# Two edge-attention stages: the order of looked-up rows and partial sums on PE, one sum beside each pair of tiles

## The chip, the cores and the metric

The kernel runs on one core of a Trainium2 chip. The metric is the device time of one execution in microseconds (us), the median of three runs.

## The reference

The program runs a graph network of eight sub-layers on 3125 nodes of 256 features and 50000 edges, four of them graph layers and four of them expert layers. The change touches the code of two of the graph layers, layer 2 ("relation") and layer 3 ("attributes"). Both are attention over edges, with a softmax over the edges that share a node. Of layer 3, what matters is:

```
qe = q[s] * SCALE + edge_attr @ Wq_rpe + bq_rpe
ke = k[t] + edge_attr @ Wk_rpe + bk_rpe
compat = einsum('ehd,ehd->eh', qe, ke)
attn = segment_softmax(compat, s, n)
out = segment_sum(v[t] * attn[..., None], s)
```

Layer 2 has the same shape with 4 heads of 64 features. There a key gets a share of a vector that belongs to the type of the edge, and the sum runs over edges with the same `dst`.

## The kernel before, in words

`tile_attention` handles the edges in tiles of 128 edges that are sorted by their node. The core works through 416 tiles in 26 groups of 16 (`size` is 16, `pairs` is 8). Layer 2 calls it with `kind == "relation"` (tiles named L2g_edges), layer 3 with `"attributes"` (L3g_edges). A third caller, layer 0, uses `"additive"` (L0g_edges), which takes other branches.

Per group of 16 tiles the five engines work as follows. They are joined by semaphores alone, and each runs its own list in the order in which it is written.

- POOL gathers one row per edge from a table (L1667), four gathers to a wait, into one of two buffers. A buffer is free once the sums of the group before last have been taken (`summed`).
- PE looks up each tile's own rows by one-hot matmuls into `look_ps`, two tiles at a time (`look_unit`, lines 1801 to 1813). `look_ps` has two buffers, so the look-up of pair u waits until DVE has used pair u - 2 (`used`).
- DVE turns a pair into scores in `score_pairs`. `key_of` (L1964, L1965) adds to the keys, `times_query` (L1971) multiplies by the looked-up queries and releases `used`, and `sum_by_head` (L1975) reduces to one number per head. The reduction of a pair comes one pair later.
- After the eighth pair come the running maxima along the tiles, in a chain of small steps between PE and DVE. This part is called the tail of the group here, and the part before it the loop.
- ACT takes the exponentials and, in the relation stage, weighs the values of the tiles (L1767). In the attributes stage DVE weighs them (`weigh_pair`, L2017).
- The weighted values of the group before (`past`) are summed on PE by one matmul per tile, `sums` (L1832), into `sum_ps`, which has two buffers in the relation stage and three in the attributes stage. `add` on DVE (L2003) adds each result to the totals of its block of nodes. A sum waits until the add of two or three tiles earlier is done.

The 16 sums and adds of the past group are spread over the present group. Before the change, PE's list in the loop is: look-ups of pairs 0 and 1, sums 0 and 1, look-up 2, sums 2 and 3, look-up 3, sums 4 and 5, look-up 4, sums 6 and 7, look-ups 5, 6 and 7. Sums 8 to 15 come in the tail. DVE's list has adds 0 to 7 in pairs 1 to 4, one in front of the reduction and one behind `times_query`. Adds 8 to 15 stand in the tail.

Of the kernel before, what the change touches and what calls it, by code (L numbers as in the profile page):

```python
# [139 lines left out]
class Program:  # L140
# [1418 lines left out]
    def tile_attention(self, name, e, kind, heads, dim, table, acc, lookup, size, extra=None):  # L1559
# [19 lines left out]
        links_n = 2 * size  # L1579
        tail = 8  # L1580
        pairs = size // 2
        units = 1 if additive else pairs
        ahead = 2
        rows_ring = 1 if additive else 2
# [4 lines left out]
        with stack:  # L1589
# [182 lines left out]
            def _(pe):  # L1772
# [44 lines left out]
                def sums(n, h, some):  # L1817
                    for k in some:
                        if not isinstance(n, int) or size * n + k >= banks:
                            pe.wait_ge(added, size * n + k - banks + 1)  # L1820
                        if k % 8 == 0:
                            pe.wait_ge(hot_ready, eights * n + k // 8 + 1)
                        if attributes:
                            if k % 2 == 0:
                                pe.wait_ge(weighed_pairs, pairs * n + k // 2 + 1)
                        elif not additive:
                            pe.wait_ge(weighed_tiles, heads * (size * n + k + 1))
                        elif k % 4 < 3:
                            pe.wait_ge(weighed_tiles, heads * (size // 4 * 3 * n + k // 4 * 3 + k % 4 + 1))
                        else:  # L1830
                            pe.wait_ge(weighed_fourths, size // 4 * n + k // 4 + 1)
                        nc.tensor.matmul(sum_ps[k % banks][:], hot[:, k, :], other[h][:, k, 0:cell],  # L1832
                                         start=True, stop=True).then_inc(summed, 1)
# [13 lines left out]
                def group(i, h, n, warm, last):  # L1847
                    had = warm or h > 0
                    past, past_h = n - 1, 1 - h
                    if additive:  # L1850
                        look_all(n, had)
                        if had:
                            sums(past, past_h, range(size - tail))
                    else:
                        block_of = None
                        for u in range(ahead):
                            if u % 4 == 0:
                                block_of = blocks_of(n, 2 * u)
                            look_unit(n, h, u, had, block_of)
                        for u in range(pairs):  # L1860
                            if had and 2 * u < size - tail:
                                sums(past, past_h, (2 * u, 2 * u + 1))
                            on = u + ahead
                            if on < pairs:
                                if on % 4 == 0:
                                    block_of = blocks_of(n, 2 * on)
                                look_unit(n, h, on, had, block_of)
                    pe.wait_ge(scored, n + 1)
                    pe.sem_inc(passed, 1)
                    for b in range(sets):  # L1870
                        ins = nc.tensor.transpose(turned_ps[b], floor[:].rearrange("p h g -> p (h g)")[:, rows * b:rows * (b + 1)],
                                                  self.ident[:])
                    ins.then_inc(turned, 1)
                    if attributes and not last:
                        turn_attributes(i + h, 1 - h)
                    if had:
                        sums(past, past_h, range(size - tail, size - tail + 2))
                    pe.wait_ge(chosen if attributes else scanned, n + 1)
                    pe.sem_inc(passed, 1)
                    if attributes:  # L1880
                        for b in range(sets):
                            ins = nc.tensor.matmul(ends_ps, head_of[:, b, :], spread[:, b].rearrange("p k g -> p (k g)"),
                                                   start=(b == 0), stop=(b == sets - 1))
                    else:
                        for k, slot in enumerate((0, SLOT - 1)):
                            at = rows * k
                            ins = nc.tensor.matmul(ends_ps[:, at:at + rows], most[:, 0, slot:slot + 1],
                                                   self.ident[0:rows, 0:rows], start=True, stop=True)
                    ins.then_inc(ends_out, 1)
                    if had:  # L1890
                        sums(past, past_h, range(size - tail + 2, size - tail + 4))
                    pe.wait_ge(lined, n + 1)
                    pe.sem_inc(passed, 1)
                    if attributes:
                        for b in range(sets):
                            ins = nc.tensor.matmul(carries_ps[:, b, :], row_of_head[:, b, :], line_most[:, 0, :],
                                                   start=True, stop=True)
                    else:
                        line_of = line_most[:].rearrange("a h k -> a (h k)")
                        for k in range(2):  # L1900
                            ins = nc.tensor.matmul(carry_ps[0][:, k:k + 1], line_of[:, k::2], ones[:, 0:1],
                                                   start=True, stop=True)
                    ins.then_inc(carried, 1)
                    if had:
                        sums(past, past_h, range(size - tail + 4, size))
                    pe.wait_ge(topped, sets * (n + 1))
                    pe.sem_inc(passed, 1)
                    for b in range(sets):
                        ins = nc.tensor.transpose(back_ps[:, rows * b:rows * (b + 1)], top[:, b, :], self.ident[0:rows, 0:rows])
                    ins.then_inc(returned, 1)  # L1910
                    if had:
                        pe.wait_ge(factored, n)
                        pe.sem_inc(passed, 1)
                        nc.tensor.matmul(factor_ps, at_last[:], (factors if attributes else factor)[:], start=True, stop=False)
                        nc.tensor.matmul(factor_ps, not_last[0:1, :], ones[:], start=False, stop=True).then_inc(factor_out, 1)
# [4 lines left out]
            def _(dve):  # L1920
# [52 lines left out]
                def sum_by_head(n, u):  # L1973
                    dve.wait_ge(used, units * n + u + 1)
                    return nc.vector.tensor_reduce(score[:, :, 2 * u:2 * u + 2].rearrange("p h j -> p j h"),  # L1975
                                                   product[:, u % 2].rearrange("p j (h d) -> p j h d", h=heads), AX.X, ALU.add)
# [21 lines left out]
                def add(n, k, block_of):  # L1998
                    dve.wait_ge(summed, size * n + k + 1)
                    if size * n + k > 0:  # L2000
                        dve.wait_ge(added, size * n + k)
                    here = acc[:, bass.ds(block_of[k % 8], 1), :]
                    tt(here, here, sum_ps[k % banks][:].unsqueeze(1), ALU.add).then_inc(added, 1)  # L2003
# [39 lines left out]
                def score_pairs(i, h, n, had):  # L2043
                    past = n - 1
                    if had:
                        block_of = blocks_of(past, 0)
                    for u in range(pairs):
                        key_made = key_of(i, h, n, u)
                        if had and 1 <= u <= 4:
                            add(past, 2 * u - 2, block_of)  # L2050
                        if had and attributes:
                            weigh_pair(past, 1 - h, u)
                        if u > 0:
                            reduced[u - 1] = own.fire(sum_by_head(n, u - 1))
                        times_query(u, key_made)
                        if had and 1 <= u <= 4:
                            add(past, 2 * u - 1, block_of)
                    dve.wait_ge(flags_in[h], 16 * flag_dmas * (i + 1))
                    if had:
                        mark_last(h)  # L2060
                    own.since(reduced[pairs - 2])
                    sum_by_head(n, pairs - 1).then_inc(scored, 1)

                def mark_last(h):
                    own.fire(ts(at_last[:], self.places[0:lanes, :], joins[h][:, 1:2], None, ALU.is_equal))
# [107 lines left out]
                for k in range(size):  # L2173
                    if k % 8 == 0:
                        block_of = blocks_of(count - 1, k)
# [1544 lines left out]
```

## Time and profile before

| what | value |
| --- | --- |
| median of three runs | 6780.05 us (6776.12 to 6780.55) |
| the profiled execution's own time | 6780.17 us |
| its span, first to last instruction | 6778.5 us |
| mean granted TensorE clock | 0.777 of full speed |
| PE, DVE, ACT, POOL busy | 4177.7, 3476.5, 1796.1, 3166.3 us |
| relation stage, 3742.4 to 4539.0 us | 796.6 us, clock 0.79 |
| attributes stage, 5687.0 to 6445.0 us | 758.0 us, clock 0.91 |

The median is within 0.2 us of the profiled execution. The stages run one after another, so a stage that becomes longer by some amount makes the program longer by the same amount. Within a stage the engines overlap, and their busy shares alone don't tell which one sets the pace. For that one follows the order of instructions through one group.

### The profile page before, as it was taken

Reading aid. Unit: us, or ns where it says so; the run is one execution under the profiler, and the core shown is the slowest. Engines: PE = TensorE matmul, PEld = TensorE weight load, DVE = VectorE, ACT = ScalarE, POOL = GpSimd, SP = SyncE. Lnnn points to the kernel's source line nnn. Section 1 sums busy time; section 2 is a strip of 40 time slices with the busy share of each in tenths; the row PEclk is TensorE's granted clock in tenths of the full one; section 3 lists DMA queues with packets and bytes.
Section 4 is the critical chain, followed back from the end, with each engine's and each line's share of the span. In section 5 each row is a group of like instructions: output and inputs, shape, how many; then the busy total and the mean of one; then the engine's idle time right before and its main releaser. Section 6 shows DMA issues by size and latency. Waiting matters only on the chain. (4 is left out here: it accounts for less than half of the span.)

```text
span 6778.5 us, 73150 instructions
## 1 busy us (share of the span) xinstructions
PE 4177.7 (62%) x19320; PEld 3158.0 (47%) x19320; DVE 3476.5 (51%) x9078; ACT 1796.1 (26%) x5509; POOL 3166.3 (47%) x2990
## 2 busy tenths in 40 slices
PE   3444366617727764444984788863199806888865
PEld 3344244416614433443763455533188703666554
DVE  7685266631134444464223788864211125888833
ACT  2120255502200002111111677761122201232211
POOL 0382477525447760574760445420477323555400
PEclk9999677758956556566997778776599958999877
DMA  2212344305623330111112656530266534555400
GB/s 76 84 63 69 100 129 130 87 21 169 186 74 103 103 90 4 18 20 29 25 17 82 179 171 190 171 118 19 68 191 201 158 77 117 147 144 145 113 11 25
DMA packets 438985, 664.87 MB, mean 98 GB/s; under 512 B 177069, under 2 KB 310418, under 8 KB 436295
## 3 DMA queue, kind: packets, MB, share of 16 engines
q0 software_dynamic: 153952, 354.45, 20.0%
q1 hardware_dynamic: 263834, 287.63, 13.4%
q10 hardware_dynamic: 20800, 18.09, 0.9%
q8 instruction: 173, 2.83, 0.2%
q14 instruction: 226, 1.85, 0.1%
HBM read 598.14 MB, written 61.67 MB: 97 GB/s over the span
## 5 line engine op out<-in xcount | busy, mean ns | idle before, releaser
L1667 POOL DMA_INDIRECT L2g_edges_other<-L2g_table,L2g_edges_picks x416 | 396.4, 953 | 558.7 <-PE L2g_edges_sum_ps L1832 227.8
L1667 POOL DMA_INDIRECT L3g_edges_other<-L3g_table,L3g_edges_picks x416 | 426.9, 1026 | 434.9 <-PE L3g_edges_sum_ps L1832 173.0
L1667 POOL DMA_INDIRECT L0g_edges_other<-L0g_other,L0g_edges_picks x416 | 429.6, 1033 | 237.8 <-issue 114.6
L1488 PE MATMUL L1g_edges_sum_ps<-L1g_edges_other,L1g_edges_hot 128*125 128x257 f32 x832 | 390.1, 621 | 187.5 <-DMA L1g_edges_other<-L1g_rows,L1g_edges_picks 107.3
L1464 POOL DMA_INDIRECT L1g_edges_other<-L1g_rows,L1g_edges_picks x416 | 406.0, 976 | 195.8 <-issue 111.5
L1767 ACT ACTIVATE L2g_edges_other<-L2g_edges_other 128x64 f32<-128x64 f32 x1664 | 402.3, 333 | 0.1
L875 POOL DMA_INDIRECT L1f_gat_edges_other<-L1f_gat_other,L1f_gat_edges_record x256 | 257.0, 1004 | 309.6 <-DMA L1f_gat_edges_record<-gate_records 228.8
L1488 PEld LDWEIGHTS L1g_edges_sum_ps<-L1g_edges_other,L1g_edges_hot 128*125 128x125 f32 x832 | 222.9, 295 | 354.5 <-DMA L1g_edges_other<-L1g_rows,L1g_edges_picks 205.5
L1832 PE MATMUL L2g_edges_sum_ps<-L2g_edges_other,L2g_edges_hot 128*125 128x260 f32 x832 | 339.3, 540 | 12.3 <-ACT L2g_edges_other L1767 6.6
L1522 DVE TENSOR_TENSOR L1g_sums<-L1g_sums,L1g_edges_sum_ps 125x257 f32 x416 | 176.0, 423 | 299.1 <-PE L1g_edges_sum_ps L1488 290.1
L1832 PE MATMUL L0g_edges_sum_ps<-L0g_edges_other,L0g_edges_hot 128*125 128x264 f32 x832 | 292.8, 496 | 55.6 <-DVE all_XT L2003 38.1
L1767 ACT ACTIVATE L0g_edges_other<-L0g_edges_other 128x64 f32<-128x64 f32 x1248 | 299.2, 333 | 0.1
L1832 PE MATMUL L3g_edges_sum_ps<-L3g_edges_other,L3g_edges_hot 128*125 128x272 f32 x832 | 274.5, 459 | 37.4 <-DVE all_XT L2003 24.6
L1801 PE MATMUL L3g_edges_look_ps<-L3g_rpe,L3g_edges_attr_t 128*128 128x256 f32 x832 | 280.5, 420 | 23.4 <-DVE L3g_edges_product L1971 22.3
L576 POOL DMA_INDIRECT src_records<-L1f_experts_src_record,L1f_experts_src_place x204 | 259.2, 1271 | 74.8 <-issue 74.5
L547 POOL DMA_INDIRECT gate_records<-place_src_gate_pairs,place_src_gate_place x176 | 236.1, 1341 | 61.2 <-issue 57.9
L576 POOL DMA_INDIRECT src_records<-experts_tiles_src_record,_experts_tiles_src_place x196 | 231.9, 1183 | 59.7 <-issue 59.1
L1832 PEld LDWEIGHTS L0g_edges_sum_ps<-L0g_edges_other,L0g_edges_hot 128*125 128x125 f32 x832 | 176.0, 234 | 149.9 <-DVE all_XT L2003 110.3
L2003 DVE TENSOR_TENSOR all_XT<-all_XT,L0g_edges_sum_ps 125x264 f32 x416 | 178.5, 429 | 128.0 <-PE L0g_edges_sum_ps L1832 92.9
L3037 PE MATMUL L2f_experts_tiles_up<-L2f_experts_tiles_xt,L2f_experts_tiles_w1s 128*128 128x256 f32 x1088 | 242.0, 381 | 2.4 <-DVEq L3132 1.2
L3049 PE MATMUL L2f_experts_tiles_down<-L2f_experts_tiles_w2s,L2f_experts_tiles_hid 128*128 128x256 f32 x1088 | 241.5, 380 | 0.0
L1811 PE MATMUL L2g_edges_look_ps<-all_X,L2g_edges_hot_t 125*128 x832 | 177.2, 296 | 92.4 <-DVE L2g_edges_kinds L1954 59.4
(911 smaller groups left out, 10262.8 us busy)
## 6 DMA issues: line engine op xcount, KB each, us to landing
L2f_experts_tiles_w1s<-in_L_ffn_W SPq DMA_DIRECT2D x34, 1024.0 KB
L2f_experts_tiles_w2s<-in_L_ffn_W SPq DMA_DIRECT2D x34, 1024.0 KB
L0f_experts_tiles_w1s<-in_L_ffn_W SPq DMA_DIRECT2D x34, 512.0 KB
L0f_experts_tiles_w2s<-in_L_ffn_W SPq DMA_DIRECT2D x34, 512.0 KB, 4.3
L2g_edges_kinds<-to_dst_types SPq DMA_DIRECT2D x26, 512.0 KB
L0g_edges_hot_t<-to_dst_local_rows SPq DMA_DIRECT2D x13, 1000.0 KB
L2g_edges_hot_t<-to_dst_local_rows SPq DMA_DIRECT2D x26, 500.0 KB
L3g_edges_hot_t<-to_src_local_rows SPq DMA_DIRECT2D x26, 500.0 KB
```

Of the source, the lines that this page charges most:

```text
L547: pool.indirect_dma_start(self.gate_records, bass.IndirectOffsetOnAxis(ap=place[:, c:c + 1], axis=0), pairs[:, c, :], None).then_inc(self. ...
L576: pool.indirect_dma_start(self.src_records, bass.IndirectOffsetOnAxis(ap=place[:, c:c + 1], axis=0), record[:, c, :], None).then_inc(self. ...
L875: pool.indirect_dma_start(other[h][:, k, :], None, other_table, bass.IndirectOffsetOnAxis(ap=other_index[h](k), axis=0)).then_inc(gathered ...
L1464: pool.indirect_dma_start(other[h][:, k, 0:width], None, table, bass.IndirectOffsetOnAxis(ap=picks[h][:, k:k + 1], axis=0)).then_inc(gathe ...
L1488: nc.tensor.matmul(sum_ps[k % 4][:], hot[h][:, k, :], other[h][:, k, :], start=True, stop=True)\
L1667: pool.indirect_dma_start(other[h][:, k, 0:rows_w], None, table, bass.IndirectOffsetOnAxis(ap=picks[h][:, k:k + 1], axis=0)).then_inc(gath ...
L1767: nc.scalar.activation(other[h][:, k, at_j], other[h][:, k, at_j], ACT.Copy, scale=other[h][:, k, width + j:width + j + 1]).then_inc(weigh ...
L1801: nc.tensor.matmul(to[:, j, :], attr_t[h][:, k // 4, :], extra[:, k % 4, :], start=True, stop=False)
L1832: nc.tensor.matmul(sum_ps[k % banks][:], hot[:, k, :], other[h][:, k, 0:cell], start=True, stop=True).then_inc(summed, 1)
L2003: tt(here, here, sum_ps[k % banks][:].unsqueeze(1), ALU.add).then_inc(added, 1)
L3037: ins = nc.tensor.matmul(up[m % 4][:, 0:SLOTS], w1s[h][:, c, 128 * m:128 * (m + 1)], xt[h][:, c, :], start=(c == 0), stop=(c == KC - 1))
L3049: ins = nc.tensor.matmul(down[k][:, 0:D], hid[h][:, m, 128 * k:128 * (k + 1)], w2s[h][:, m, :], start=(m == 0), stop=(m == hc - 1))
```

## The change

On PE the loop now has the look-up two pairs ahead in front of one sum per pair: look-ups 0 and 1, look-up 2, sum 0, look-up 3, sum 1, and so on to look-up 7, sum 5, and then sums 6, 7 and 8. Sum 9 alone stands where sums 8 and 9 stood. On DVE one add per pair stands in front of the reduction, add u - 1 in pair u, and add 7 follows the last reduction. No instruction is added or removed, and the additive kind keeps its order.

```diff
+        while_turned = 1 if additive else 2
...
                         for u in range(pairs):
-                            if had and 2 * u < size - tail:
-                                sums(past, past_h, (2 * u, 2 * u + 1))
                             on = u + ahead
                             if on < pairs:
                                 if on % 4 == 0:
                                     block_of = blocks_of(n, 2 * on)
                                 look_unit(n, h, on, had, block_of)
+                            if had:
+                                sums(past, past_h, (u,))
+                        if had:
+                            sums(past, past_h, (pairs,))
...
                     if had:
-                        sums(past, past_h, range(size - tail, size - tail + 2))
+                        sums(past, past_h, range(size - tail + while_turned - 1, size - tail + 2))
...
                         key_made = key_of(i, h, n, u)
-                        if had and 1 <= u <= 4:
-                            add(past, 2 * u - 2, block_of)
+                        if had and u > 0:
+                            add(past, u - 1, block_of)
                         if had and attributes:
                             weigh_pair(past, 1 - h, u)
                         if u > 0:
                             reduced[u - 1] = own.fire(sum_by_head(n, u - 1))
                         times_query(u, key_made)
-                        if had and 1 <= u <= 4:
-                            add(past, 2 * u - 1, block_of)
                     dve.wait_ge(flags_in[h], 16 * flag_dmas * (i + 1))
                     if had:
                         mark_last(h)
                     own.since(reduced[pairs - 2])
                     sum_by_head(n, pairs - 1).then_inc(scored, 1)
+                    if had:
+                        add(past, pairs - 1, block_of)
```

## Rows read from the trace of the kernel before

**Rows 1.** The page's first line.

```profile
span 6778.5 us, 73150 instructions
```

**Rows 2.** Windows of 25 relation loops: one loop, and the sum over all.

```profile
core 0: us, PE busy (x) PEld busy (x) DVE busy (x) ACT busy (x) POOL busy (x), PEclk, DMA share, GB/s
...
4102.40:4120.00 17.60, 13.11 (x86) 8.10 (x84) 17.55 (x35) 17.57 (x70) 11.54 (x13) 0.94 0.83 266
...
sum 460.10, PE 341.59 PEld 210.20 DVE 442.30 ACT 459.06 POOL 256.04; mean PE 13.66 PEld 8.41 DVE 17.69 ACT 18.36 POOL 10.24
```

**Rows 3.** Windows of 25 attributes loops: one loop, and the sum over all.

```profile
5999.10:6015.70 16.60, 12.65 (x81) 9.53 (x79) 16.17 (x42) 6.08 (x16) 11.59 (x12) 1.00 0.76 190
...
sum 419.90, PE 326.85 PEld 246.28 DVE 404.31 ACT 148.81 POOL 279.43; mean PE 13.07 PEld 9.85 DVE 16.17 ACT 5.95 POOL 11.18
```

**Rows 4.** Timeline of DVE, one relation loop: start, us, what, [idle before].

```profile
4103.14 0.69 DVE L1971 TENSOR_TENSOR L2g_edges_product<-L2g_edges_product,L2g_edges_look_ps 128x512 f32<-128x512 f32 x1
...
4111.71 0.42 DVE L2003 TENSOR_TENSOR all_XT<-all_XT,L2g_edges_sum_ps 125x260 f32 x1
4112.05 0.69 DVE L1975 TENSOR_REDUCE L2g_edges_score<-L2g_edges_product 128x8 f32<-128x512 f32 x1
4112.64 0.68 DVE L1971 TENSOR_TENSOR L2g_edges_product<-L2g_edges_product,L2g_edges_look_ps 128x512 f32<-128x512 f32 x1
...
4116.55 0.68 DVE L1971 TENSOR_TENSOR L2g_edges_product<-L2g_edges_product,L2g_edges_look_ps 128x512 f32<-128x512 f32 x1
```

**Rows 5.** Timeline of PE, the same relation loop and its end.

```profile
4104.41 0.38 PE L1811 MATMUL L2g_edges_look_ps<-all_X,L2g_edges_hot_t 125*128 x2
...
4105.59 1.45 PE L1832 MATMUL L2g_edges_sum_ps<-L2g_edges_other,L2g_edges_hot 128*125 128x260 f32 x4
...
4120.14 0.40 PE L1871 MATMUL L2g_edges_turn_ps<-all_ident,L2g_edges_score 128*64 128x128 f32 x1 [3.26 <-DVE L2g_edges_score L1975]
```

**Rows 6.** Timeline of DVE, one attributes loop.

```profile
6000.11 0.41 DVE L1971 TENSOR_TENSOR L3g_edges_product<-L3g_edges_product,L3g_edges_look_ps 128x256 f32<-128x256 f32 x1
...
6001.17 0.44 DVE L2003 TENSOR_TENSOR all_XT<-all_XT,L3g_edges_sum_ps 125x272 f32 x1 [0.32 <-PE L3g_edges_sum_ps L1832]
...
6008.38 0.69 DVE L2017 TENSOR_TENSOR L3g_edges_other<-L3g_edges_other 128x512 f32<-128x512 f32 x1
6008.98 0.42 DVE L1975 TENSOR_REDUCE L3g_edges_score<-L3g_edges_product 128x32 f32<-128x256 f32 x1
6009.31 0.42 DVE L1971 TENSOR_TENSOR L3g_edges_product<-L3g_edges_product,L3g_edges_look_ps 128x256 f32<-128x256 f32 x1
...
6012.83 0.42 DVE L1971 TENSOR_TENSOR L3g_edges_product<-L3g_edges_product,L3g_edges_look_ps 128x256 f32<-128x256 f32 x1
```

**Rows 7.** Timeline of PE, the same attributes loop.

```profile
6000.33 1.15 PE L1832 MATMUL L3g_edges_sum_ps<-L3g_edges_other,L3g_edges_hot 128*125 128x272 f32 x4 [0.66 <-DVE L3g_edges_other L2017]
...
6005.77 0.59 PE L1801 MATMUL L3g_edges_look_ps<-L3g_rpe,L3g_edges_attr_t 128*128 128x256 f32 x2
...
6007.03 1.13 PE L1832 MATMUL L3g_edges_sum_ps<-L3g_edges_other,L3g_edges_hot 128*125 128x272 f32 x4
...
6009.87 0.67 PE L1801 MATMUL L3g_edges_look_ps<-L3g_rpe,L3g_edges_attr_t 128*128 128x256 f32 x2 [0.45 <-DVE L3g_edges_product L1971]
```

**Rows 8.** Windows: the first relation loop, and a stretch within a later group.

```profile
3740.40:3757.50 17.10, 14.09 (x71) 7.68 (x71) 15.27 (x25) 0.00 (x0) 9.59 (x11) 0.50 0.75 235
...
4041.00:4045.00 4.00, 4.00 (x18) 2.51 (x17) 2.29 (x4) 4.00 (x19) 2.81 (x3) 0.50 0.83 248
```

**Rows 9.** Timeline of PE in that later stretch, relation stage.

```profile
4041.46 0.61 PE L1811 MATMUL L2g_edges_look_ps<-all_X,L2g_edges_hot_t 125*128 x2
...
4043.40 2.09 PE L1832 MATMUL L2g_edges_sum_ps<-L2g_edges_other,L2g_edges_hot 128*125 128x260 f32 x4
```

**Rows 10.** Timeline of DVE in the same stretch.

```profile
4044.78 0.42 DVE L2003 TENSOR_TENSOR all_XT<-all_XT,L2g_edges_sum_ps 125x260 f32 x1 [0.58 <-PE L2g_edges_sum_ps L1832]
```

**Rows 11.** Timeline of PE, attributes stage, start of a group.

```profile
6026.54 1.17 PE L1801 MATMUL L3g_edges_look_ps<-L3g_rpe,L3g_edges_attr_t 128*128 128x256 f32 x2
...
6027.82 1.17 PE L1801 MATMUL L3g_edges_look_ps<-L3g_rpe,L3g_edges_attr_t 128*128 128x256 f32 x2
```

## The prediction, made before the changed kernel was run

> **What bounds the kernel now.** I read the page first. PE, DVE and POOL are each busy for about half of the span or more, which names no bound. The span of 6778.5 us [rows 1] is the sum of stages that run one after another. The diff touches two of them, so I read the timeline of one group in each, engine by engine, and then windows over all loops.
>
> In the relation stage a shown loop lasts 17.60 us and DVE is busy in 17.55 of them [rows 2]. DVE's operations stand back to back there. The same holds in the attributes stage, 16.17 of 16.60 us [rows 3]. The loop is DVE's. PE has pauses in it, and waits 3.26 us for the last scores at its end [rows 5]. Over all 25 loops that carry sums of a past group the mean is 460.1 / 25 = 18.40 us for relation and 419.9 / 25 = 16.80 us for attributes [rows 2, 3].
>
> **The change part by part.** No instruction is added or taken away, so nothing is to be priced but order and waits. What counts is which chain each order closes.
>
> Before, add k of the past group never waits long: PE had both sums of a pair ahead of the next look-up. A look-up of pair u + 2 waits for `times_query` of pair u, and what it feeds is needed only by the key of pair u + 2. DVE has the whole of pair u + 1 to cover it.
>
> After, PE's list is look-up u + 2, then sum u. DVE's list in pair u + 1 is key, add u, (weigh), reduction of pair u, `times_query` of pair u + 1. Add u waits for sum u. Sum u stands behind look-up u + 2. Look-up u + 2 waits for `times_query` of pair u, which has just ended. DVE runs its list in order, so the reduction and the next `times_query` are queued behind add u. Only the key of pair u + 1 lies beside PE's work. So each pair becomes a closed ring through both engines, and the two-pair lead of the look-up buffers is lost. This goes for u = 0 to 5, six rings per group. Sum 6 has no look-up ahead of it, and it and sum 7 wait only for adds already done, so pair 7 is DVE's own again.
>
> The ring in the relation stage, at the high clock, by steps:
> - `times_query`, its end, then PE's start: 0.68 us for the operation [rows 4] and 0.15 for the release. The release is 6009.87 - 6009.31 - 0.41 = 0.15 [rows 6, 7]
> - look-up of a pair, from its start to the sum's start: 4105.59 - 4104.41 = 1.18 [rows 5]
> - start of a sum to start of its add, where DVE stood waiting: 6001.17 - 6000.33 = 0.84 [rows 6, 7]
> - add to reduction 4112.05 - 4111.71 = 0.34, and reduction to `times_query` 0.59 [rows 4]
>
> The sum is 3.78 us. DVE's own work for such a pair is an add of 0.34, the reduction of 0.59 and two operations of about 0.60 each, together 2.13. The ring is the longer by 1.65 us.
>
> At the low clock the look-up takes 4043.40 - 4041.46 = 1.94 us [rows 9], and sum to add 4044.78 - 4043.40 = 1.38 [rows 9, 10], in a stretch whose granted clock is 0.50, which is the 1.2 GHz level [rows 8]. The ring is then 0.68 + 0.15 + 1.94 + 1.38 + 0.34 + 0.59 = 5.08 us.
>
> Six rings take the place of the stretch between `times_query` of pair 0 and that of pair 6, which is 4116.55 - 4103.14 = 13.41 us now [rows 4]. Pair 7 gets one add of 0.34. The new loop is 17.60 - 13.41 + 0.34 + 6 rings = 4.53 us + 6 rings: 27.2 us at the high clock, 35.0 at the low one. Against the mean of 18.40 that is 8.8 or 16.6 us more per group.
>
> The ring in the attributes stage has the weighing in it too. `times_query` to PE's start is 6009.87 - 6009.31 = 0.56, the look-up 6007.03 - 6005.77 = 1.26 [rows 6, 7], sum to add 0.84, the add 0.34, weighing to reduction 6008.98 - 6008.38 = 0.60, reduction to `times_query` 0.33 [rows 6]. High clock: 3.93 us. Low clock: each half of a look-up takes 6027.82 - 6026.54 = 1.28 [rows 11], so 2.56 for the pair, and sum to add 1.38 as above, together 5.77 us. The stretch replaced is 6012.83 - 6000.11 = 12.72 [rows 6]. New loop: 16.60 - 12.72 + 0.34 + 6 rings = 4.22 us + 6 rings: 27.8 or 38.8 us, against 16.80. That is 11.0 or 22.0 us more.
>
> The tail loses sum 8, behind which DVE's second step there waits, and gains add 7, 0.34 us. I put it at zero: the two are of one size. The gathers are released later in the loop, since sums 3 and 7 come later. POOL is busy for 256 / 25 = 10.2 us of a relation loop of 18.4 and 11.2 of an attributes loop [rows 2, 3], and the group grows by more than the release is put off, so the next keys do not wait for them. ACT's weighing, busy for 18.36 of 18.40 us [rows 2], fits in the longer loop. If that cover failed, DVE would wait for gathers, at the most for POOL's 10.2 us of a relation loop, 256 us over the 25 groups. SP's queue is not moved.
>
> **Which clock.** The ring lets PE rest: at the high clock it works 2.0 of 3.8 us in relation, from the start of the look-up to that of the add, and 2.1 of 3.9 in attributes. The trace shows a fall after a rest of 3.26 us [rows 5], and the first relation loop, which has look-ups and no sums, stays at 0.50 from end to end, though PE is busy in 14.09 of its 17.10 us [rows 8]. A loop of rings has PE resting more than that loop, which is the nearest row, so I take one ring in six at the high clock for relation. The attributes loops stand nearer to the high clock, 1.00 against 0.94 in the shown ones [rows 2, 3], so there I take three of six, halfway between the ends.
> - relation: 4.53 + 5 x 5.08 + 3.78 = 33.7 us, 15.3 more, times 25 groups: 383 us
> - attributes: 4.22 + 3 x 3.93 + 3 x 5.77 = 33.3 us, 16.5 more, times 25: 413 us
>
> The sum is 796 us. The profiled execution took 6780.17 us, beside a span of 6778.5, and the median is 6780.05, so both give the same start: 6780 + 796 = 7576 us.
>
> The Trainium skill (TensorE: Matmul & The Clock Gate, section HAM oscillation) tells of a matmul kernel whose bursts of about 2 us stand between waits of 3 to 5 us, and which starts every burst at the low clock. The pause of 3.26 us in this trace agrees with it. Who takes only pauses of that size for harmful keeps the high clock in the rings, whose pauses are 1.8 us, and gets the 7275 us of the first rival.
>
> **The rivals.**
> - The ring is there and PE keeps the high clock. For it speaks that the loops now run at 0.94 and 1.00 [rows 2, 3] with pauses of half a microsecond. Against it, the pauses become 1.8 us in every ring. It gives 25 x 8.8 + 25 x 11.0 = 495 us more: 7275 us.
> - All rings run at the low clock, in both stages. For it speaks the first relation loop [rows 8]. Against it, the attributes loops reach the high clock easily [rows 3]. It gives 25 x 16.6 + 25 x 22.0 = 965 us more: 7745 us.
> - Faster: the even spread fills PE's pause of 3.26 us, PE enters the tail at the high clock and sum 8 is out of it. Relation would then have its DVE-bound loop of 17.60 - 0.34 = 17.3 in place of 18.4 us, attributes 16.3 in place of 16.8, and some 1 us per tail: 25 x (1.1 + 0.5 + 2) = 90 us less, 6690 us. It decides if the ring is no longer than DVE's own 2.13 us for the pair. By the rows it is 3.78, so PE's look-up would have to be free.
> - No change: the sums go ahead of the look-ups after all, since both only share an engine. Then the loop stays DVE's, 6780 us. PE's list is in written order in every loop I read, which speaks against it.
>
> **How the numbers follow.** Forecast 0.62, high clock 0.14, all low 0.19, faster 0.03, no change 0.02. The range is from 7290 to 7750 us: it takes in the low-clock end and nearly reaches the high-clock one, leaving out the side where the ring doesn't close. All ring cases are slower, so slower by over 0.2% has 0.95, within 0.2% (14 us, about what a measurement of this kernel can tell from no change) 0.02, faster 0.03.
>
> **What would show it.** In the changed trace the add in pairs 1 to 6 has idle time of DVE in front of it, put down to PE's sum, of about 1.7 us and more, and look-ups have idle time put down to DVE's `times_query` in all of pairs 2 to 7. The distance from one `times_query` to the next is near 3.8 us at the high clock and 5.1 or 5.8 at the low one. Loops are some 33 us long, tails stay near their length, the granted clock of the relation stage falls from 0.79 toward 0.55. The additive stage doesn't move. The prediction is wrong if the add finds its sum ready, if the clock holds, or if a gather comes late enough for a key to wait.

## The result: 7602.66 us after 6780.30, and what the profile shows

The changed kernel takes 7602.66 us in the median of four runs (7599.27 to 7614.64), beside 6780.30 us for the kernel before (6776.12 to 6783.65). The ratio is 1.122, with an interval of 1.1203 to 1.1236. The forecast was 7576 us, in a range from 7290 to 7750. The page of the profiled execution begins:

```profile
span 7600.3 us, 73150 instructions
## 1 busy us (share of the span) xinstructions
PE 4579.0 (60%) x19320; PEld 3322.0 (44%) x19320; DVE 3501.9 (46%) x9078; ACT 1798.4 (24%) x5509; POOL 3178.8 (42%) x2990
```

The span is 821.8 us longer [rows 1], with the same number of instructions. DVE is busy for as long as before within 1%, so its share falls. PE is busy 401 us more with the same matmuls, since more of them run at the low clock.

The windows over the 25 loops answer to [rows 2, 3]. The first fence has one relation loop and the sum over all, one attributes loop and the sum over all, and then the sums over 24 relation tails and over 24 attributes tails, all of the changed kernel:

```profile
core 0: us, PE busy (x) PEld busy (x) DVE busy (x) ACT busy (x) POOL busy (x), PEclk, DMA share, GB/s
4227.60:4262.80 35.20, 23.34 (x88) 11.93 (x86) 17.88 (x34) 19.59 (x74) 7.93 (x9) 0.54 0.32 92
...
sum 860.30, PE 560.86 PEld 288.45 DVE 445.81 ACT 503.10 POOL 201.94; mean PE 22.43 PEld 11.54 DVE 17.83 ACT 20.12 POOL 8.08
...
6351.40:6382.60 31.20, 19.10 (x88) 12.68 (x87) 16.30 (x42) 3.34 (x10) 7.17 (x8) 0.82 0.28 68
...
sum 783.70, PE 469.44 PEld 304.55 DVE 405.80 ACT 110.16 POOL 191.82; mean PE 18.78 PEld 12.18 DVE 16.23 ACT 4.41 POOL 7.67
...
sum 287.70, PE 269.32 PEld 160.92 DVE 200.15 ACT 62.29 POOL 189.68; mean PE 11.22 PEld 6.71 DVE 8.34 ACT 2.60 POOL 7.90
...
sum 331.90, PE 300.49 PEld 213.92 DVE 231.19 ACT 98.53 POOL 196.69; mean PE 12.52 PEld 8.91 DVE 9.63 ACT 4.11 POOL 8.20
```

The same sums over the tails of the kernel before, relation and then attributes:

```profile
sum 283.50, PE 274.19 PEld 169.24 DVE 193.65 ACT 100.83 POOL 109.71; mean PE 11.42 PEld 7.05 DVE 8.07 ACT 4.20 POOL 4.57
...
sum 285.30, PE 255.85 PEld 181.69 DVE 219.97 ACT 60.81 POOL 116.92; mean PE 10.66 PEld 7.57 DVE 9.17 ACT 2.53 POOL 4.87
```

| mean us | before | forecast | after | groups | us in all |
| --- | --- | --- | --- | --- | --- |
| relation loop | 18.40 | 33.7 | 860.3 / 25 = 34.4 | 25 | +400 |
| attributes loop | 16.80 | 33.3 | 783.7 / 25 = 31.3 | 25 | +364 |
| relation tail | 11.81 | 11.8 | 287.7 / 24 = 12.0 | 24 | +4 |
| attributes tail | 11.89 | 11.9 | 331.9 / 24 = 13.8 | 24 | +47 |

These make 815 of the 822 us. DVE is busy for 17.8 of the 34.4 us of a relation loop, where it was busy for nearly all of one.

The ring (the closed chain of waits through both engines) is to be seen in DVE's timeline, here one ring of a relation loop, from one `times_query` to the next, answering to [rows 4]:

```profile
4233.64 0.68 DVE L1974 TENSOR_TENSOR L2g_edges_product<-L2g_edges_product,L2g_edges_look_ps 128x512 f32<-128x512 f32 x1
4234.24 0.68 DVE L1968 TENSOR_TENSOR L2g_edges_product<-L2g_edges_other,L2g_edges_look_ps 128x512 f32<-128x512 f32 x1
4237.77 0.43 DVE L2006 TENSOR_TENSOR all_XT<-all_XT,L2g_edges_sum_ps 125x260 f32 x1 [2.86 <-PE L2g_edges_sum_ps L1833]
4238.12 0.68 DVE L1978 TENSOR_REDUCE L2g_edges_score<-L2g_edges_product 128x8 f32<-128x512 f32 x1
4238.71 0.68 DVE L1974 TENSOR_TENSOR L2g_edges_product<-L2g_edges_product,L2g_edges_look_ps 128x512 f32<-128x512 f32 x1
```

DVE's code stands three lines lower in the changed kernel: `times_query` is L1974 and `add` L2006. From one `times_query` to the next is 5.07 us, and 2.86 of them are the wait of the add for its sum. PE's timeline of the same ring shows the other side, answering to [rows 9]:

```profile
4234.46 0.61 PE L1812 MATMUL L2g_edges_look_ps<-all_X,L2g_edges_hot_t 125*128 x2 [1.90 <-DVE L2g_edges_product L1974]
...
4236.40 1.23 PE L1833 MATMUL L2g_edges_sum_ps<-L2g_edges_other,L2g_edges_hot 128*125 128x260 f32 x2
4239.53 0.60 PE L1812 MATMUL L2g_edges_look_ps<-all_X,L2g_edges_hot_t 125*128 x2 [1.90 <-DVE L2g_edges_product L1974]
```

PE starts its look-up 0.14 us after `times_query` ended, takes 1.94 us to the sum, and the sum reaches DVE 1.37 us later. Then PE has nothing to do for 1.90 us. Both engines wait for one another in turn.

In an attributes loop the ring shows both clocks, answering to [rows 6]. DVE's timeline:

```profile
6356.55 0.41 DVE L1974 TENSOR_TENSOR L3g_edges_product<-L3g_edges_product,L3g_edges_look_ps 128x256 f32<-128x256 f32 x1
...
6360.54 0.41 DVE L1974 TENSOR_TENSOR L3g_edges_product<-L3g_edges_product,L3g_edges_look_ps 128x256 f32<-128x256 f32 x1
...
6369.24 0.41 DVE L1974 TENSOR_TENSOR L3g_edges_product<-L3g_edges_product,L3g_edges_look_ps 128x256 f32<-128x256 f32 x1
...
6373.54 0.44 DVE L2006 TENSOR_TENSOR all_XT<-all_XT,L3g_edges_sum_ps 125x272 f32 x1 [3.56 <-PE L3g_edges_sum_ps L1833]
...
6374.83 0.41 DVE L1974 TENSOR_TENSOR L3g_edges_product<-L3g_edges_product,L3g_edges_look_ps 128x256 f32<-128x256 f32 x1
```

The first ring shown takes 3.99 us, the last one shown 5.59. PE's timeline has the look-ups of these two:

```profile
6357.10 0.67 PE L1802 MATMUL L3g_edges_look_ps<-L3g_rpe,L3g_edges_attr_t 128*128 128x256 f32 x2 [1.99 <-DVE L3g_edges_product L1974]
...
6369.80 1.19 PE L1802 MATMUL L3g_edges_look_ps<-L3g_rpe,L3g_edges_attr_t 128*128 128x256 f32 x2 [1.99 <-DVE L3g_edges_product L1974]
...
6372.38 1.01 PE L1833 MATMUL L3g_edges_sum_ps<-L3g_edges_other,L3g_edges_hot 128*125 128x272 f32 x2
```

The second of them takes 6372.38 - 6369.80 = 2.58 us to the sum, as at 1.2 GHz [rows 11], where the high clock takes 1.26 [rows 7]. PE's rest in front of them is 1.99 us in both.

### The profile page after: what moved, and what is told of

It is laid out like the page before. It is cut to its first block and busy times, and to the rows that moved or that the text cites. A ratio compares the mean times of both kernels' runs of the same rounds, so it can differ in the third digit from the quotient of the medians.

```text
span 7600.3 us, 73150 instructions
## 1 busy us (share of the span) xinstructions
PE 4579.0 (60%) x19320; PEld 3322.0 (44%) x19320; DVE 3501.9 (46%) x9078; ACT 1798.4 (24%) x5509; POOL 3178.8 (42%) x2990
## 3 DMA queue, kind: packets, MB, share of 16 engines
q1 hardware_dynamic: 263834, 287.63, 12.2%
## 5 line engine op out<-in xcount | busy, mean ns | idle before, releaser
L1668 POOL DMA_INDIRECT L2g_edges_other<-L2g_table,L2g_edges_picks x416 | 422.5, 1016 | 922.1 <-issue 490.6
L1668 POOL DMA_INDIRECT L3g_edges_other<-L3g_table,L3g_edges_picks x416 | 419.0, 1007 | 841.3 <-issue 449.8
L1802 PE MATMUL L3g_edges_look_ps<-L3g_rpe,L3g_edges_attr_t 128*128 128x256 f32 x832 | 335.8, 491 | 253.1 <-DVE L3g_edges_product L1974 251.8
L1833 PE MATMUL L2g_edges_sum_ps<-L2g_edges_other,L2g_edges_hot 128*125 128x260 f32 x832 | 434.2, 658 | 32.6 <-DVE all_XT L2006 25.6
L1812 PE MATMUL L2g_edges_look_ps<-all_X,L2g_edges_hot_t 125*128 x832 | 238.1, 386 | 306.2 <-DVE L2g_edges_product L1974 246.1
L2006 DVE TENSOR_TENSOR all_XT<-all_XT,L2g_edges_sum_ps 125x260 f32 x416 | 174.7, 420 | 466.0 <-PE L2g_edges_sum_ps L1833 459.1
L1488 PEld LDWEIGHTS L1g_edges_sum_ps<-L1g_edges_other,L1g_edges_hot 128*125 128x125 f32 x832 | 223.8, 296 | 354.6 <-DMA L1g_edges_other<-L1g_rows,L1g_edges_picks 210.1
L1833 PE MATMUL L3g_edges_sum_ps<-L3g_edges_other,L3g_edges_hot 128*125 128x272 f32 x832 | 373.2, 588 | 4.4 <-DVE all_XT L2006 2.9
L2006 DVE TENSOR_TENSOR all_XT<-all_XT,L3g_edges_sum_ps 125x272 f32 x416 | 181.3, 436 | 414.1 <-PE L3g_edges_sum_ps L1833 401.6
L1802 PEld LDWEIGHTS L3g_edges_look_ps<-L3g_rpe,L3g_edges_attr_t 128*128 128x128 f32 x832 | 151.6, 228 | 323.6 <-issue 322.3
L1725 ACT ACTIVATE L3g_edges_hot<-all_places,L3g_to_src_local 128x125 f32<-128x125 f32 x416 | 125.9, 385 | 671.8 <-PE L3g_edges_sum_ps L1833 671.8
L1833 PEld LDWEIGHTS L2g_edges_sum_ps<-L2g_edges_other,L2g_edges_hot 128*125 128x125 f32 x832 | 206.8, 296 | 127.0 <-DVE all_XT L2006 84.7
```

The source lines that it names most:

```text
L1488: nc.tensor.matmul(sum_ps[k % 4][:], hot[h][:, k, :], other[h][:, k, :], start=True, stop=True)\
L1668: pool.indirect_dma_start(other[h][:, k, 0:rows_w], None, table, bass.IndirectOffsetOnAxis(ap=picks[h][:, k:k + 1], axis=0)).then_inc(gath ...
L1802: nc.tensor.matmul(to[:, j, :], attr_t[h][:, k // 4, :], extra[:, k % 4, :], start=True, stop=False)
L1812: nc.tensor.matmul(to[:, j, 0:width], hot_t[h][:, k, :], here, start=(p == 0), stop=(p == 2))
```

## The experiments

All stages but the two are left as they are in each, and the kernel before was timed beside them. Nine kernels were run.

**Open the ring on PE.** Label a_sum_first.

```diff
+                            if had:
+                                sums(past, past_h, (u,))
                             on = u + ahead
                             if on < pairs:
                                 ...
                                 look_unit(n, h, on, had, block_of)
-                            if had:
-                                sums(past, past_h, (u,))
```

> As the changed kernel, but on PE sum u stands in front of look-up u + 2 and not behind it; DVE's list is untouched. Ring theory: the add in pair u + 1 then waits for a sum that stands behind look-up u + 1, one pair further back, so the ring opens, DVE stands back to back again in the loops and the six long idle times in front of the add (2.85 us in relation, 1.97 to 3.56 us in attributes) are gone. Relation loops 17.3 to 18.5 us, attributes loops 16.3 to 17.0 us, whole program 6680 to 6800 us. Rival, that one sum per pair costs by itself (PE switches between look-up and sum twice as often, one add per pair holds DVE up): the time stays above 7200 us. Rival, that the later release of the gathers costs: idle time of DVE in front of the keys that is put down to gathers, and a time between the two.

Measured: 6814.22 us beside 6771.43, ratio 1.0061 (1.0049 to 1.0073). The relation loops are 467.2 / 25 = 18.7 us, 0.2 more than expected, the attributes loops 419.3 / 25 = 16.8. DVE's timeline in a relation loop at the high clock:

```profile
3957.67 0.42 DVE L2006 TENSOR_TENSOR all_XT<-all_XT,L2g_edges_sum_ps 125x260 f32 x1
3958.01 0.68 DVE L1978 TENSOR_REDUCE L2g_edges_score<-L2g_edges_product 128x8 f32<-128x512 f32 x1
3958.60 0.68 DVE L1974 TENSOR_TENSOR L2g_edges_product<-L2g_edges_product,L2g_edges_look_ps 128x512 f32<-128x512 f32 x1
3959.20 0.68 DVE L1968 TENSOR_TENSOR L2g_edges_product<-L2g_edges_other,L2g_edges_look_ps 128x512 f32<-128x512 f32 x1
3959.79 0.42 DVE L2006 TENSOR_TENSOR all_XT<-all_XT,L2g_edges_sum_ps 125x260 f32 x1
```

The add finds its sum ready and the pair takes 2.12 us. Exchanging two calls in PE's list gives back nearly all of the loss. So neither one sum per pair nor one add per pair makes it. The rest, some 40 us, puts the time just over the expected range. Most of it sits in the attributes tails, 315.0 / 24 = 13.1 us, 30 us more in all than before, which e_eight_in_tail takes up. The relation stage has 15 us more, in loops and tails together.

**Open the ring on DVE.** Label c_add_behind.

```diff
-                        if had and u > 0:
-                            add(past, u - 1, block_of)
                         ...
                         times_query(u, key_made)
+                        if had and u > 0:
+                            add(past, u - 1, block_of)
```

> As the changed kernel, PE's list untouched (look-up in front of the sum), but on DVE the add in pair u stands behind times_query and not in front of the reduction. Ring theory: sum u, which stands behind look-up u + 2, is then needed only after times_query of pair u + 1, so the ring spans two pairs: at the high clock 0.83 + 1.18 + 0.84 = 2.85 us from times_query to the add, then 0.34 + 0.60 + 0.59 to the times_query two pairs on, 4.4 us for two pairs against 4.26 us of DVE's own work. The loops fall back to 17.5 to 19.5 us (relation) and 16.5 to 18.5 us (attributes), the program to 6740 to 6880 us. Rival, that PE's order alone makes the loss (look-ups delayed by sums that wait for adds): it stays above 7200 us.

Measured: 6857.09 us beside 6771.43, ratio 1.0128 (1.0113 to 1.0143). The loops are 477.9 / 25 = 19.1 and 437.9 / 25 = 17.5 us, the attributes tails 315.9 / 24 = 13.2. PE's order is that of the changed kernel, and still the loss is gone but for a tenth. So PE's order alone costs 1.3% at the most. It needs an add ahead of `times_query` to close the ring.

**One stage alone.** Label b_attr_only. The order goes by `attributes`: the relation stage keeps two sums in front of the look-up and its adds in pairs 1 to 4, the attributes stage has the change.

```diff
-                            if had:
-                                sums(past, past_h, (u,))
+                            if had and attributes:
+                                sums(past, past_h, (u,))
```

> The attributes stage has the changed order, the relation stage the order of before. Ring theory: the two stages add up and don't touch each other. The traces show 411 us more for the attributes stage's loops and tails and 404 us for relation, so this one takes 6780 + 411 = 7191 us, and up to 7225 us. Rival, that one stage's loss hides or makes some of the other's (clock carried on, heat or power): over 30 us away from 7191.

Measured: 7182.50 us beside 6771.43, ratio 1.0607 (1.0589 to 1.0626), against 7191 expected. It is 411 us more than the kernel before timed beside it, as much as loops and tails of this stage had gained in the changed kernel. The two stages add up.

**Half a look-up out of the ring.** Label h_half.

```diff
                     for j in range(2):
+                        if j == 1 and between:
+                            between()
                         k, to = 2 * u + j, look_ps[u % 2]
...
-                                look_unit(n, h, on, had, block_of)
-                            if had:
-                                sums(past, past_h, (u,))
+                                look_unit(n, h, on, had, block_of, (lambda: sums(past, past_h, (u,))) if had else None)
+                            elif had:
+                                sums(past, past_h, (u,))
```

> The changed kernel, but sum u stands between the two tiles of look-up u + 2, behind the first and in front of the second. Ring theory: half a look-up leaves the ring, 0.97 us at the low clock and 0.59 at the high one in relation, 1.28 and 0.63 in attributes. With six rings a relation loop falls from 34.4 to 28.6 us or less (24 where the clock rises too), an attributes loop from 31.4 to 24.5 to 27.5, program 7200 to 7370 us. Rival, that the place of the sum against the look-up's last matmul is all or nothing: the loops stay near 34 and 31 us, or fall back to 18 and 17.

Measured: 7263.05 us beside 6775.55, ratio 1.0714 (1.0691 to 1.0736). The loops are 713.5 / 25 = 28.5 us, as expected, and 602.0 / 25 = 24.1 us, just under the expected 24.5 to 27.5. DVE's timeline, relation:

```profile
3816.00 0.68 DVE L1978 TENSOR_TENSOR L2g_edges_product<-L2g_edges_product,L2g_edges_look_ps 128x512 f32<-128x512 f32 x1
...
3819.16 0.42 DVE L2010 TENSOR_TENSOR all_XT<-all_XT,L2g_edges_sum_ps 125x260 f32 x1 [1.88 <-PE L2g_edges_sum_ps L1837]
...
3820.10 0.68 DVE L1978 TENSOR_TENSOR L2g_edges_product<-L2g_edges_product,L2g_edges_look_ps 128x512 f32<-128x512 f32 x1
```

The ring is 4.10 us, 0.97 less than 5.07, which is half a look-up of 1.94. Six times 0.97 is 5.8 us, and the relation loop is 34.4 - 28.5 = 5.9 us shorter: what stands in front of the sum is paid in full, six times per group. In attributes the clock rose as well, to 0.97 and more in every loop, so the 7.2 us there are not the half look-up alone.

**The clock's share.** Label d_fill12.

```diff
                             if had:
                                 sums(past, past_h, (u,))
+                            if had and u < pairs - ahead:
+                                fill(12)
...
+                def fill(count):
+                    for _ in range(count):
+                        nc.tensor.matmul(factor_room[:, 256:512], self.identb[0:128, 0:NP],
+                                         self.hi_wide[:, 0:16, :].rearrange("p a b -> p (a b)"),
+                                         start=True, stop=True)
```

> The changed kernel with 12 extra bf16 matmuls of 256 columns into an unused part of PSUM behind each sum of pairs 0 to 5, where PE rests 1.9 to 2.0 us; the output is as before. Ring theory with the clock as its second term: the extra work fills PE's pause (some 1.3 us at the high clock), the clock stays at 2.4 GHz and the ring is 3.8 us in relation in place of 5.07 and 3.95 in attributes in place of 4.0 to 5.6. Relation loops 27 to 29 us in place of 34.4, attributes loops 27.5 to 29 in place of 31.4, attributes tails 12 to 13.5 in place of 13.8, program 7270 to 7380 us. Rival, that the ring's length is latency and not clock: no gain, or a loss where the extra work at the low clock (2.6 us) overruns the pause, 7600 to 7800 us.

Measured: 7340.58 us beside 6771.43, ratio 1.0838 (1.0822 to 1.0854), 262 us less than the changed kernel, with more work on PE. The loops are 700.9 / 25 = 28.0 and 700.8 / 25 = 28.0 us. PE's timeline in a relation ring:

```profile
3817.84 0.70 PE L1833 MATMUL L2g_edges_sum_ps<-L2g_edges_other,L2g_edges_hot 128*125 128x260 f32 x2
3818.38 1.47 PE L1838 MATMUL L2g_edges_factor_ps<-all_hi_wide,all_identb 128*125 128x256 bf16 x12
3820.45 0.43 PE L1812 MATMUL L2g_edges_look_ps<-all_X,L2g_edges_hot_t 125*128 x2 [0.59 <-DVE L2g_edges_product L1982]
```

The ring is 3.86 us from one `times_query` to the next and PE rests 0.59 us of it. The granted clock is 0.86 to 1.00 in the relation loops and 0.97 to 1.00 in the attributes loops, where the changed kernel had 0.50 to 0.60 and 0.74 to 0.89. So the loss has two terms: the ring at the high clock, and what the low clock adds to it.

**The tail.** Label e_eight_in_tail: a_sum_first with sum 8 where it was before.

```diff
-        while_turned = 1 if additive else 2
+        while_turned = 1
...
-                        if had:
-                            sums(past, past_h, (pairs,))
```

> As a_sum_first (sum u in front of look-up u + 2), but sum 8 stays in the tail with sum 9 and is not moved into the end of the loop. In a_sum_first the loops are as long as before, while the attributes tails are 13.1 us in place of 11.9 with the granted clock in them at 0.72 in place of 0.82, and PE rests 1.26 us behind sum 9. Clock theory: without sum 8 PE works too little in the first half of the tail, the clock falls and sums 12 to 15 and the next look-ups run at 1.2 GHz. With sum 8 back the attributes tails are 11.8 to 12.2 us and the program takes 6760 to 6795 us. Rival, that ACT's later one-hot build (it waits for sum 7) or the later gathers make the tail long: the tails stay at 13 us and the program at 6800 to 6830 us.

Measured: 6783.14 us beside 6775.55, ratio 1.0005 (0.9993 to 1.0017). The attributes tails are 287.5 / 24 = 12.0 us again. In a_sum_first a tail of an attributes group looks like this on PE:

```profile
6023.25 0.62 PE L1833 MATMUL L3g_edges_sum_ps<-L3g_edges_other,L3g_edges_hot 128*125 128x272 f32 x2
6025.14 0.28 PE L1885 MATMUL L3g_edges_turn_ps<-L3g_edges_spread,L3g_edges_head_of 128*16 128x32 f32 x4 [1.26 <-DVE L3g_edges_spread L2102]
...
6027.97 3.99 PE L1833 MATMUL L3g_edges_sum_ps<-L3g_edges_other,L3g_edges_hot 128*125 128x272 f32 x8
```

and in e_eight_in_tail like this:

```profile
5748.47 2.00 PE L1833 MATMUL L3g_edges_sum_ps<-L3g_edges_other,L3g_edges_hot 128*125 128x272 f32 x4
5750.40 0.29 PE L1883 MATMUL L3g_edges_turn_ps<-L3g_edges_spread,L3g_edges_head_of 128*16 128x32 f32 x4
...
5752.55 1.66 PE L1833 MATMUL L3g_edges_sum_ps<-L3g_edges_other,L3g_edges_hot 128*125 128x272 f32 x6
5755.53 0.72 PE L1833 MATMUL L3g_edges_sum_ps<-L3g_edges_other,L3g_edges_hot 128*125 128x272 f32 x2 [1.33 <-DVE all_XT L2004]
```

With sum 8 moved away PE rests 1.26 us, and the last four sums take 3.99 us, 1 us each. With sum 8 there, PE has no rest in this tail, whose first two sums run at the low clock (2.00 us), and three of the last four sums take 1.66, the fourth then waits for an add of DVE.

The rest does not by itself bring the clock down. Two tails of a_sum_first:

```profile
6022.40:6036.20 13.80, 11.88 (x45) 8.72 (x46) 9.39 (x33) 5.51 (x17) 9.75 (x10) 0.67 0.54 149
...
6139.60:6151.30 11.70, 8.55 (x50) 6.15 (x51) 9.40 (x31) 3.67 (x10) 8.35 (x9) 1.00 0.53 148
```

Both lack sum 8, and PE rests 1.23 us in the same place of the second (1.26 in the first). In 4 of the 24 tails the clock holds at 1.00, and they take 11.6 to 12.0 us. In the other 20 it is 0.55 to 0.72, and they take 12.2 to 14.3. So the length goes with the clock and not with the place of sum 8. With sum 8 back, 23 of the 24 tails have 0.77 or more. ACT still waits for sum 7 before it builds its one-hots, and the gathers still come later, so these two do not make the tail long. Relation gains from sum 8 in the tail too: its tails are 277.5 / 24 = 11.6 us in place of 291.2 / 24 = 12.1, its loops 457.4 / 25 = 18.3 in place of 18.7.

**Filling the pause of the kernel before, and both together.** Labels f_before_fill, g_sum_first_fill and i_eight_tail_fill. The edit, for the first and the last of them:

```diff
+                    if not additive:
+                        fill(16)
                     pe.wait_ge(scored, n + 1)
```

> The kernel before, with 16 extra bf16 matmuls of 256 columns into an unused part of PSUM at the end of each loop of both stages, where PE rests 3.3 us (relation) and 2.6 us (attributes); output as before. Clock theory: PE comes into the tail at the high clock. Relation tails 10.4 to 11.2 us in place of 11.8, relation loops 17.6 to 18.0 in place of 18.4, attributes tails 11.4 in place of 11.9. Program 6690 to 6750 us, a ratio of 0.987 to 0.996. Rival, that the tail's length is DVE's and PE's latency and not clock: 6770 to 6790 us.

Measured: 6752.02 us beside 6775.55, ratio 0.9961 (0.9945 to 0.9976), so 2 us over the expected range. The tails are 264.1 / 24 = 11.0 and 276.8 / 24 = 11.5 us, as expected within 0.2 us. The relation loops are 463.5 / 25 = 18.5 us, not shorter as expected. A relation tail on PE now has two sums behind the transposes in 1.11 us. The first line is the same place in the kernel before, where they take 2.03:

```profile
4120.33 2.03 PE L1832 MATMUL L2g_edges_sum_ps<-L2g_edges_other,L2g_edges_hot 128*125 128x260 f32 x4
...
3809.89 1.96 PE L1837 MATMUL L2g_edges_factor_ps<-all_hi_wide,all_identb 128*125 128x256 bf16 x16
3813.23 0.27 PE L1879 MATMUL L2g_edges_turn_ps<-all_ident,L2g_edges_score 128*64 128x128 f32 x1 [1.38 <-DVE L2g_edges_score L1983]
3813.38 1.11 PE L1832 MATMUL L2g_edges_sum_ps<-L2g_edges_other,L2g_edges_hot 128*125 128x260 f32 x4
```

g_sum_first_fill is a_sum_first with `fill(12)` there and, for attributes, `fill(8)` in front of the wait for `chosen`.

> a_sum_first (sum u in front of look-up u + 2, sum 8 in the loop) with 12 extra matmuls at the end of each loop and, in the attributes stage, 8 behind sum 9 where PE rests 1.26 us. Clock theory: loops 17.3 (relation) and 16.4 (attributes), tails 10.5 to 11.3 and 11.4 to 12.0, since sum 8 no longer stands in front of DVE's second step. Program 6660 to 6740 us, under f_before_fill. Rival: the extra work at the low clock delays PE's steps in the tail as much as it wins, 6780 us or more.

Measured: 6773.70 us beside 6775.55, ratio 0.9996 (0.9984 to 1.0008), not the 6660 to 6740 expected. It wins back 40 us on a_sum_first and no more. The attributes stage did what was expected: its tails are 282.6 / 24 = 11.8 us at a granted clock of 0.88 to 1.00, without sum 8 and with the rest filled:

```profile
5760.52 1.04 PE L1838 MATMUL L3g_edges_factor_ps<-all_hi_wide,all_identb 128*125 128x256 bf16 x8
5761.92 0.28 PE L1895 MATMUL L3g_edges_turn_ps<-L3g_edges_spread,L3g_edges_head_of 128*16 128x32 f32 x4 [0.36 <-DVE L3g_edges_spread L2112]
```

This is a second way to the same result as e_eight_in_tail: it is the clock that made those tails long. The relation stage missed: 458.2 / 25 = 18.3 us in the loops where 17.3 were expected, and 279.3 / 24 = 11.6 in the tails where 10.5 to 11.3 were. Of its loops 12 ran at 0.96 to 1.00 and took 17.2 to 17.8 us, the other 13 at 0.79 to 0.88 and took 18.7 to 20.1. Why the clock is low in these is open.

> e_eight_in_tail (sum u in front of look-up u + 2, sum 8 in the tail) with the 16 extra matmuls of f_before_fill at the end of each loop. If the loop order of e_eight_in_tail and the filled pause add up, the tails are 11.0 (relation) and 11.5 us (attributes) as in f_before_fill and the loops 18.3 and 16.7 as in e_eight_in_tail: some 25 x (0.1 + 0.8 + 0.1 + 0.4) = 35 us under the kernel before, 6735 to 6750 us, a ratio of 0.994 to 0.997. Rival: the relation loops start at the low clock more often, as they did in f_before_fill (18.5 us), and it is no better than f_before_fill's 0.9961.

Measured: 6775.28 us beside 6780.95, ratio 0.9989 (0.9975 to 1.0002). The two don't add up. Its tails are 279.5 / 24 = 11.6 and 281.5 / 24 = 11.7 us, 0.6 and 0.2 us longer than in f_before_fill. DVE is busy 202.59 against 196.52 us in the relation tails, a quarter of a microsecond per tail, which is about the add that was moved there (0.34). That explains less than half of the 0.6, and the rest is open. f_before_fill is the fastest of all kernels timed.

## Why the prediction was right, and where it was off

- **The ring.** Add u waits for sum u, the sum for look-up u + 2, the look-up for `times_query` of pair u: shown from both sides. Opening it on PE or on DVE takes the loss of 12.2% down to 0.6% or 1.3%, and halving the look-up in it shortens it by half a look-up.
- **Its size.** Relation at the low clock: 5.08 forecast, 5.07 measured. Attributes at the high clock: 3.93 and 3.99. Attributes at the low one: 5.77 forecast, and 5.59 in the longest ring shown, whose look-up took 2.58 us (2.56 forecast) but whose sum ran in part at the high clock. The nearest rows of before carried these numbers. Relation at the high clock was forecast as 3.78 and is 3.86 in d_fill12.
- **Which clock.** One ring in six at the high clock was taken for relation. The loops are 34.4 us, between 33.7 and the 35.0 of the low end, so it was a little less, and the term was too small by some 17 us. The reason given for it was that PE rests more in the rings than in the first relation loop. h_half speaks against rest as the measure (last section), so the good guess for relation is in part luck. For attributes three of six were taken. The granted clock of a shown loop is 0.82, so the high clock held for more than half of the time, and the loop is 31.3 us where 33.3 was said. This term was too large by 25 x 2.0 = 49 us. The row that pointed to it, 1.00 in the loops of before [rows 3], was used but not followed far enough.
- **The tail at zero.** This step was wrong for attributes: 1.9 us per group, 47 us. I had weighed sum 8 against add 7 on DVE, and left out the clock: without sum 8 PE rests, and in most tails the second half runs at the low clock. Between a_sum_first and e_eight_in_tail, which differ in the place of sum 8 alone, this is 315.0 - 287.5 = 27.5 us over 24 tails, and by the ratios (1.0061 and 1.0005) some 38 us of the program, with the relation stage in it. How often the clock falls without sum 8 (20 of 24 tails) the runs show, and why it holds in the other four they don't. The other 0.7 us per tail, between a_sum_first and the changed kernel, was not taken apart.
- **The errors** have opposite signs and nearly cancel: 49 us too much in the attributes loops, 17 too little in the relation loops, 51 too little in the tails, and 7 outside of all of these. That 7576 came within 0.4% of 7602.66 is luck. The terms were worse than the sum.
- **The covers.** POOL's gathers came later, as said, and no key waited for them: the idle time in front of DVE's keys is put down to look-ups alone in the changed trace, 41.7 and 64.3 us in all. ACT's weighing fitted in.
- **The rivals.** The high-clock one fell: the clock of a relation loop is 0.54 in the shown group. d_fill12 is what it would look like, and it comes out at 7341 us where the rival said 7275. Of the 66 us, 27 are in loops a little longer than the rival's (28.0 and 28.0 us where it had 27.2 and 27.8), and 30 in the tails, 23 of them in the attributes tails, which run at 0.60 for the most part. The all-low one fell for attributes and nearly held for relation. The faster one needed sums that don't hold up DVE. Even a_sum_first, which has them, isn't faster, and neither is e_eight_in_tail, though the shortest relation loop of both, at the high clock, is 17.2 us where 17.6 was the shortest before. Their mean loops are 18.7 and 18.3 us, as many run in part at the low clock.
- **The rule of the Trainium skill** on bursts of matmuls with waits of 3 to 5 us between them (TensorE: Matmul & The Clock Gate, section HAM oscillation) was weighed against the rows. This trace shows the clock down in whole relation loops with rests of 1.90 us, so who took only the longer waits for harmful was wrong here.

## What to carry to other kernels

Before an instruction is moved in an in-order list, follow the ring through all engines: what does it wait for, what waits behind it, and does that come back to the instruction that now stands in front of it. Two buffers give a lead of two steps only as long as no engine's list has something else in it that needs the step just begun. When a ring makes PE rest, price the ring at both clocks, and ask the same of each stretch from which a matmul is taken away: taking one sum off PE in the attributes tail made the tail longer by 1.1 us.

## What the runs showed of the hardware

- Extra matmuls made two kernels faster. 72 more per group, 12 behind each of six sums, took 262 us off the changed kernel, and 16 per group took 0.4% off the kernel before.
- With rests of 1.90 us in each ring of 5.07 us the relation loops of the changed kernel had a granted clock of 0.50 to 0.60. With rests of 1.99 us the attributes loops had 0.74 to 0.89, and the clock went up and down within a loop.
- Neither the length of PE's rests nor its busy share tells the clock of a stretch here. In h_half PE rests 1.05 us in each relation ring and 1.39 in each attributes ring, and is busy for 77% of a relation loop and 61% of an attributes loop. The clock is low in the first and high in the second:

```profile
4053.00:4081.50 28.50, 21.99 (x88) 12.47 (x86) 17.87 (x34) 18.59 (x72) 6.67 (x7) 0.56 0.37 108
...
6060.70:6084.70 24.00, 14.63 (x88) 10.58 (x87) 16.22 (x42) 3.59 (x10) 7.43 (x8) 0.99 0.37 92
```

- What does tell it is open. The two stages differ in the matmuls of their look-ups.
- A sum's result reaches DVE 1.37 us after the sum's start at 1.2 GHz (relation, 260 columns), and 0.84 us after it at 2.4 GHz (attributes, 272 columns) [rows 6, 7].
